# Two store counters for expert results, and one ring of five PSUM banks for scores, keys and maxima

### What is the reference?

```python
def _L1_attn_ref(h_t, ...):          # 8 heads, latent width 32, rotary part 32
    c_q = h_t @ W_DQ + b_DQ
    c_kv = h_t @ W_DKV + b_DKV
...
    scores = jnp.einsum('bhsd,bhtd->bhst', q, k) * scale
    attn = jax.nn.softmax(scores, axis=-1)
    o = jnp.einsum('bhst,bhtd->bhsd', attn, v_c)
    return o @ W_O + b_O

def _L1_ffn_ref(tokens, gate_w, gate_b, w1, b1, w2, b2):    # 8 experts, 2 of them a token, hidden width 512
    logits = jnp.einsum('btd,ed->bte', tokens, gate_w) + gate_b
    weights, expert_ixs = jax.lax.top_k(logits, K)
    weights = jax.nn.softmax(weights, axis=1)
...
    for e in range(E):
        h = jax.nn.relu(jnp.einsum('btd,fd->btf', tokens, w1[e]) + b1[e])
        y = jnp.einsum('btf,df->btd', h, w2[e]) + b2[e]
        results = results + gate_per_expert[..., e:e + 1] * y
    return results

    x = x + 0.5 * _L0_ffn_ref(_layernorm(x), ...)
    x = x + _L0_attn_ref(_layernorm(x), ...)
    x = x + 0.5 * _L0_ffn_ref(_layernorm(x), ...)
    x = x + 0.5 * _L1_ffn_ref(_layernorm(x), ...)
    x = x + _L1_attn_ref(_layernorm(x), ...)
    x = x + 0.5 * _L1_ffn_ref(_layernorm(x), ...)
```

### What was edited?

- The results of experts are counted by two semaphores, one for even and one for odd tiles. GpSimd waits for the stores of two tiles before instead of the last; empty rows are sent to one of two spare regions by the parity of the tile.
- SyncE loads the weights of the first two tiles of a pass before it waits for all scatters; the table of tiles is made right after the last positions, and its running sum over experts is one product and one reduction.
- The combine of the first item of the attention moves from GpSimd to VectorE. The set-up of the attention waits for the last results of the matmuls instead of their stores.
- In the attention the ring has five banks (0, 1, 2, 3, 7) and holds scores, turned scores, keys and rows of maxima, in the order of issue.
- The values' matmuls are issued at the quarter 2 (first of a group) or 1, the sums at quarter 3 as before. The side program does the latent keys' matmul three slots later and the first division one slot earlier.
- Some SBUF tiles are allocated in another order.

```diff
-NRES = NPLACE + TS
+NRES = NPLACE + 2 * TS
+NOWHERE = 2 ** 20
...
-RING_BANKS = (1, 2, 3, 7)
+RING_BANKS = (0, 1, 2, 3, 7)
...
         if _t == 0 and key_at(_u) is not None:
-            shared_at.append((0, H1 * _b + key_at(_u)))
+            tile_at.append((2, H1 * _b + key_at(_u)))
         if _t == 3 and rows_at(_u) is not None:
-            shared_at.append((1, NQ * _b + rows_at(_u)))
+            tile_at.append((3, NQ * _b + rows_at(_u)))
+def ring_bank(kind, k):
+    return RING_BANKS[tile_n[kind, k] % RING]
...
+        y_out = [sem(f"y_out{odd}") for odd in range(2)]
...
+        def results_out(n):
+            return 16 * T * (n // 2 + 1)
...
             for r in range(2):
                 sp.wait_ge(table_ready, r + 1)
+                def all_scattered(k):
+                    sp.wait_ge(scattered[k], 128 * len(range(k, NB, NL)) * (r + 1))
+                if r == 0:
+                    all_scattered(0)
+                for j in range(2):
+                    load_weights(r, j)
                 for k in range(NL):
-                    done = [b for b in range(NB) if b % NL == k]
-                    sp.wait_ge(scattered[k], 128 * len(done) * (r + 1))
+                    all_scattered(k)
                 for j in range(NT):
-                    load_tile(r, j)
-                sp.wait_ge(y_out, 16 * T * NT * (r + 1))
+                    if j >= 2:
+                        load_weights(r, j)
+                    load_rows(r, j)
+                for n in ((r + 1) * NT - 1, (r + 1) * NT - 2):
+                    sp.wait_ge(y_out[n % 2], results_out(n))
...
                     pool.wait_ge(yt_ready, n + 1)
-                    if n > 0:
-                        pool.wait_ge(y_out, 16 * T * n)
+                    if n >= 2:
+                        pool.wait_ge(y_out[n % 2], results_out(n - 2))
                     for t in range(T):
                         nc.gpsimd.indirect_dma_start(
                             out=yrow,
                             out_offset=bass.IndirectOffsetOnAxis(ap=goal[:, n % TRING, t:t + 1], axis=0),
-                            in_=yt[:, n % 2, t, :], in_offset=None).then_inc(y_out, 16)
+                            in_=yt[:, n % 2, t, :], in_offset=None).then_inc(y_out[n % 2], 16)
...
             def side(b):                                   # GpSimd
                 yield from idle(LEAD - 25)
-                pool.wait_ge(gathered[b % 2], 32 * (b // 2 + 1))
+                if b > 0:
+                    pool.wait_ge(gathered[b % 2], 32 * (b // 2 + 1))
...
             def side(b):                                   # TensorE
                 mm(ps[0:3 * DC, SIDE, :], flat(wdq), mlane.xnT).then_inc(cq_psum, 1)
-                yield from idle(3)
+                yield from idle(6)
                 pe.wait_ge(cqT_ready, b + 1)
...
-                yield from idle(6 + POST_AT - LEAD + 7)
+                yield from idle(3 + POST_AT - LEAD + 7)
...
             def main(b, u, t):                             # TensorE
-                def ring_free(n):
+                def ring_free(tile):
+                    n = tile_n[tile]
                     if n >= RING:
                         kind, k = tile_at[n - RING]
-                        pe.wait_ge((nm_ready, p_ready)[kind], k + 1)
+                        pe.wait_ge((nm_ready, p_ready, ks_ready, mrow_ready)[kind], k + 1)
+                    return RING_BANKS[n % RING]
...
                 if t == 0 and key_at(u) is not None:
                     h = key_at(u)
-                    shared_free((0, H1 * b + h))
...
-                    mm(ps[0:KS, 0, :], qk[:, h, :], kT[:, a, :]).then_inc(kh_psum, 1)
+                    bank = ring_free((2, H1 * b + h))
+                    mm(ps[0:KS, bank, :], qk[:, h, :], kT[:, a, :]).then_inc(kh_psum, 1)
...
-                if t == 3 and values_at(u) is not None:
+                if values_at(u) is not None and t == (2 if values_at(u)[1] == 0 else 1):
                     q, k = values_at(u)
                     pe.wait_ge(p_ready, H1 * T * b + (q * T + k + 1) * HQ)
...
                     for i in range(HQ):
                         mm(ps[DC * i:DC * (i + 1), 4, :], ckt[:, a, k, :], PT[:, k % 2, i, :], k == 0, k == T - 1)
+                if t == 3 and values_at(u) is not None:
+                    q, k = values_at(u)
                     for i in range(HQ):
                         m = mm(ps[DC * i:DC * (i + 1), 5, :], ones[:, 0:DC], PT[:, k % 2, i, :], k == 0, k == T - 1)
                     m.then_inc(pv_psum, 1)
...
                     if n >= TRING:                         # VectorE, expert pass
-                        dve.wait_ge(y_out, 16 * T * (n - TRING + 1))
-                    nc.vector.tensor_copy(goal[:, n % TRING, :], xt[:, n % TRING, :, D].bitcast(U32))
+                        dve.wait_ge(y_out[n % 2], results_out(n - TRING))
+                    nc.vector.tensor_tensor(goal[:, n % TRING, :], xt[:, n % TRING, :, D].bitcast(U32),
+                                            place[:, 2 * NB + 1 + n % 2, :], ALU.min)
...
                     if n >= 2:
-                        dve.wait_ge(y_out, 16 * T * (n - 1))
+                        dve.wait_ge(y_out[n % 2], results_out(n - 2))
                     nc.vector.tensor_copy(flat(yt[:, n % 2]), ps[:, 6 + n % 2, :]).then_inc(yt_ready, 1)
...
             def attention_setup():
-                dve.wait_ge(y_out, 16 * T * NT)
+                dve.wait_ge(yT_ready, NT)
...
             def side(b):                                   # VectorE
                 yield from idle(LEAD - 20)
+                if b == 0:
+                    dve.wait_ge(gathered[0], 32)
+                    combine(0, gy[:, 0]).then_inc(combined, 3)
...
-                yield
+                yield from idle(3)
                 dve.wait_ge(ckt_psum, b + 1)
...
-                yield from idle(5 + 41)
+                yield from idle(3 + 40)
                 divide(b, 0)
-                yield from idle(POST_AT - LEAD - 40)
+                yield from idle(POST_AT - LEAD - 39)
                 divide(b, 1)
```

More of the change, by code:

```diff
@@ L128 @@
 tile_at = []
-shared_at = []
 for _s, _items in main_slots():
@@ L162 @@
 C_FOUR = C_BASE + E
-NCONST = C_FOUR + 2 * NCMP
+C_TRI = C_FOUR + 2 * NCMP
+NCONST = C_TRI + E * E
 DELTA_W = 2 * TOPK
@@ L221, in constants @@
     c[:, C_FOUR:C_FOUR + 2 * NCMP] = np.tile(np.eye(2 * NCMP), (CT, 1))
+    c[:, C_TRI:C_TRI + E * E] = np.tri(E).reshape(-1)
     return c
@@ L276, in build @@
         full = sb("full", [P, E, CAP // TS])
-        jump = sb("jump", [P, E])
+        jump, upto_e = sb("jump", [P, E]), sb("upto_e", [P, E, E])
         after, hop = sb("after", [P, NT, E]), sb("hop", [P, NT, E])
-        place = sb("place", [P, NB * 2 + 1, T], U32)
+        place = sb("place", [P, NB * 2 + 3, T], U32)
         tabf, tab = sb("tabf", [P, 2, NT]), sb("tab", [P, 2 * NT], I32)
@@ L381, in build @@
             wt, bcol = sb("wt", [P, TRING, WCOLS], F32R), sb("bcol", [P, TRING, FC + 1])
-            xt, yt = sb("xt", [P, TRING, T, RW]), sb("yt", [P, 2, T, D])
-            goal = sb("goal", [P, TRING, T], U32)
+            xt = sb("xt", [P, TRING, T, RW])
             xTh, xTl = sb("xTh", [P, 2, S], F32R), sb("xTl", [P, 2, S], F32R)
-            hf, hh, hl = sb("hf", [P, 2, S]), sb("hh", [P, 2, FC, S], F32R), sb("hl", [P, 2, FC, S], F32R)
+            hf = sb("hf", [P, 2, S])
+            yt, goal = sb("yt", [P, 2, T, D]), sb("goal", [P, TRING, T], U32)
             yT = sb("yT", [P, 2, S])
+            hh, hl = sb("hh", [P, 2, FC, S], F32R), sb("hl", [P, 2, FC, S], F32R)
         with ExitStack() as scope:
+            ks, cqs = sb("ks", [KS, 2, H1, S], F32R), sb("cqs", [KS, 2, 3, S], F32R)
+            kT = sb("kT", [P, 2, S])
+            inv0, off, onum = sb("inv0", [P, S]), sb("off", [P, S]), sb("onum", [P, S])
+            gy = sb("gy", [P, 2, 2, T, D])
+            oT = sb("oT", [P, NQ, S])
+            cqT, cqR = sb("cqT", [3 * DC, S]), sb("cqR", [3 * DC, S], F32R)
+            kR = sb("kR", [KS, S], F32R)
+            ckt = sb("ckt", [P, 2, T, DC])
+            nm = sb("nm", [P, 2, NQ, T, HQ])
+            PT = sb("PT", [P, 2, HQ, S])
             mlane, glane = Lane("m_", bank=SIDE), Lane("g_", bank=SIDE)
@@ L391, in build @@
             glane.xn_again = sb("g_xn_again", [P, T, RW])[:]
[L392 to L400, removed]
         with ExitStack() as scope:
@@ L440, in build @@
             sem("pTs_psum"), sem("pTs_ready"))
-        comb_psum, comb_ready, o_psum, bo_ready = (sem("comb_psum"), sem("comb_ready"), sem("o_psum"),
-                                                   sem("bo_ready"))
+        comb_psum, comb_ready, o_psum, bias_ready = (sem("comb_psum"), sem("comb_ready"), sem("o_psum"),
+                                                   sem("bias_ready"))
         lg_psum, pm_ready, pm_psum, dg_ready, nm1_ready = (sem("lg_psum"), sem("pm_ready"), sem("pm_psum"),
@@ L453, in build @@
```

(77 more changed lines are left out.)

3 lines of the change are left out of this document (removed).

### Where does the old version spend its time?

The page is one execution under the profiler, slowest core; times in us unless marked ns, Lnnn a source line. Parts: engine busy times, 40 slices in busy tenths (PEclk is TensorE's granted clock), DMA queues, the critical chain, the costliest instruction groups (busy, mean ns, idle before and its releaser), DMA issues.

```text
span 1654.2 us, 20320 instructions
## 1 busy us (share of the span) xinstructions
PE 1251.0 (76%) x6546; PEld 811.7 (49%) x6546; DVE 976.1 (59%) x3210; ACT 654.6 (40%) x1473; POOL 452.1 (27%) x520
## 2 busy tenths in 40 slices
PE   4778787887888754888827978888888796488880
PEld 2556565665666543666603333333333343366660
DVE  3666867767666443666627566657556563366654
ACT  1232332422323213666603544444445443366660
POOL 1133022010220221444543124132242012144551
PEclk9768897988989766999958989989989897699995
DMA  9843920000000004555310000000000000455535
GB/s 331 294 136 127 370 73 14 1 14 1 14 14 1 14 13 160 200 196 192 131 54 13 13 14 13 21 19 13 1 13 14 1 14 13 157 201 198 192 133 166
DMA packets 79369, 147.07 MB, mean 89 GB/s; under 512 B 15616, under 2 KB 41120, under 8 KB 73248
## 3 DMA queue, kind: packets, MB, share of 16 engines
q1 hardware_dynamic: 69280, 125.25, 22.2%
q0 software_dynamic: 9984, 20.53, 3.6%
HBM read 80.41 MB, written 65.34 MB: 88 GB/s over the span
## 4 chain that ended last, share of the span: by engine, by line
PE 57%; DVE 23%; issue 7%; ACT 5%; DMA 4%; POOL 3%; SPq 1%; POOLq 0%; DVEq 0%; ACTq 0%
PE ps L702 51%; PE ps L705 6%; DVE nm L1851 3%; POOL yrow L663 2%; DMA yrow<-yt,goal 2%; ACT light_arena L1182 1%; DVE light_stats L1392 1%; DVE light_arena L1415 1%; DVE light_arena L1453 1%; POOL xrow L632 1%; DVE ks L1859 1%; ACT light_arena L1145 1%; DVE light_arena L1417 1%; DMA gz<-yrow 1%; DVE oT L1795 1%
## 5 line engine op out<-in xcount | busy, mean ns | idle before, releaser
L1851 DVE TENSOR_REDUCE nm<-ps 128x1 f32<-128x512 f32 x256 | 172.4, 687 | 176.0 <-PE ps L702 175.2
L663 POOL DMA_INDIRECT yrow<-yt,goal x184 | 181.0, 984 | 235.0 <-DMA yrow<-yt,goal 125.0
L1324 ACT ACTIVATE PT<-ps 128x512 f32<-128x512 f32 x256 | 147.8, 595 | 222.1 <-PE ps L702 221.6
L1729 DVE TENSOR_TENSOR hl<-hf,hh 128x512 fp32r<-128x512 f32 x184 | 129.1, 701 | 107.2 <-ACT hh L1241 104.1
L1234 ACT ACTIVATE hf<-ps,bcol 128x512 f32<-128x512 f32 x184 | 126.7, 688 | 119.7 <-PE ps L702 68.7
L702 PE MATMUL ps<-xTh,wt 128*128 128x512 f32 x368 | 131.0, 438 | 49.8 <-issue 46.7
L702 PE MATMUL ps<-ks,cqs 102*128 102x512 f32 x256 | 127.3, 503 | 9.2 <-DVE ks L1859 8.4
L702 PE MATMUL ps<-cqs,ks 102*128 102x512 f32 x256 | 119.3, 473 | 7.4 <-ACT cqs L1335 4.1
L702 PE MATMUL ps<-hh,wt 128*128 128x512 f32 x368 | 117.9, 402 | 0.0
L702 PEld LDWEIGHTS ps<-ks,cqs 102*128 102x128 f32 x256 | 51.8, 202 | 97.3 <-issue 67.9
L702 PEld LDWEIGHTS ps<-pA,light_arena 128*128 128x128 f32 x512 | 78.8, 223 | 41.0 <-issue 30.8
(11 more groups left out here) (324 smaller groups left out, 2489.5 us busy)
## 6 DMA issues: line engine op xcount, KB each, us to landing
wt<-wsplit SPq DMA_DIRECT2D x46, 1024.0 KB, 4.9
xrow<-empty SPq DMA_DIRECT2D x2, 16770.0 KB, 50.6
xt<-xrow SPq DMA_DIRECT2D x46, 258.0 KB, 4.6
wsplit<-split SPq DMA_DIRECT2D x16, 512.0 KB, 2.9
stage<-in_w_dram SPq DMA_DIRECT2D x16, 256.0 KB, 3.6
gy<-yrow SPq DMA_DIRECT2D x16, 256.0 KB, 3.3
gz<-yrow SPq DMA_DIRECT2D x16, 256.0 KB, 4.9
yrow<-yt,goal POOLq DMA_INDIRECT x184, 3.6
```

What stands on the lines that cost most here:

```text
L663: nc.gpsimd.indirect_dma_start(out=yrow, out_offset=bass.IndirectOffsetOnAxis(ap=goal[:, n % TRING, t:t + 1], axis=0), in_=yt[:, n % 2, t, ...
L1324: nc.scalar.activation(PT[:, k % 2, t, :], ps[:, RING_BANKS[tile_n[1, n] % RING], :], ACT.Exp).then_inc(p_ready, 1)
L1729: nc.vector.tensor_tensor(hl[:, n % 2, c, :], hf[:, k % 2, :], hh[:, n % 2, c, :].bitcast(F32), ALU.subtract).then_inc(hl_ready, 1)
L1851: nc.vector.tensor_reduce(nm[:, a, h // HQ, t, h % HQ:h % HQ + 1], ps[:, RING_BANKS[tile_n[0, n] % RING], :], X, ALU.max, negate=True).the ...
```

### How fast was the old version?

| what | value |
|---|---|
| median of three runs | 1658.82 us (1653.46 to 1662.57) |
| the profiled execution, its own time | 1656.0 us |
| its span in the profile | 1654.2 us |
| TensorE busy | 1251.0 us, 76% |
| VectorE busy | 976.1 us, 59% |
| ScalarE busy | 654.6 us, 40% |
| GpSimd busy | 452.1 us, 27% |
| mean granted TensorE clock | 0.866 of full speed |
| chain that ended last, by engine | PE 57%, DVE 23%, issue 7%, ACT 5%, DMA 4%, POOL 3% |

### What did the forecast say?

The prediction took result stores to hold back the expert passes, with TensorE the limit once two tiles are in flight, and TensorE waits to slow the attention; 40 + 6 + 5 + 18 = 69 us, from 1659 to 1590 us, range 1565 to 1618.

### What happened to the run time?

Change in run time: +5.4%.

The kernel takes 1741.84 us (median of four runs, 1739.89 to 1750.44) against 1656.14 us (median of four runs of the kernel before, one more than the three ahead of the prediction): a ratio of 1.0539, with a 95% interval of 1.0501 to 1.0577. It is 5.4% slower, where 1590 us were forecast. The profiled execution took 1739.89 us, with a span of 1738.3 us and a mean granted clock of 0.839.

The account below looks back on a forecast made before the run.

Parts of the forecast that it names:

- the ring of five banks: Attention: part of the 17.6 us TensorE waited for keys before turning maxima in the shared bank, within the 18 us gain.
- a way to the other side: Attention: held keys stall the tile five places on, losing 77 us; kernel ends at 1667 us; chance of slower 0.02.
- The sum: Whole kernel: gains of 40 + 6 + 5 + 18 = 69 us, from 1659 to 1590 us.
- the price of 1.2 us: Attention: stall per held key, about half the mean wait of 2.2 us, at all 64 keys.
- The prediction's bad case: Attention: each held key stalls a later tile 1.2 us, 77 us lost, kernel at 1667 us; chance of slower 0.02.
- The two counters: Expert passes: two tiles in flight make TensorE the limit, about 0.9 us per tile, 20 us a pass, 40 in all.
- The early weights: Start of each expert pass: first row load, 3.99 us long, freed of its company; 3 us a pass, 6 us.
- The first combine on VectorE: First combine, moved from GpSimd: 4.68 us of products and two additions behind them shrink by an estimated 5 us.
- The attention's side program: Attention: three more slots hide 18.1 us of query-bias waits; with key waits, less the values' give-back, 18 of 36 us.

### Why was the prediction wrong?

**The main cause: the ring of five banks costs 89 to 101 us.** The kernel lost 86 us (1656.1 to 1741.8), the attention alone 107. With the ring alone put into the old kernel the attention took 676.4 us instead of 575.7; with the ring alone taken out of the new one it took 594.1 us instead of 682.8. The prediction took the common ring as a gain of part of the 17.6 us that transposes of the maxima waited in the old shared bank. The danger, each key stalling the tile five places on, it saw and priced at 1.2 us a key, 77 us in all and 1667 us for the kernel, but only as a way to the other side with a chance of 2%. That mechanism is what happened. A score's bank is free after one row maximum of 0.69 us. A key's bank passes through three engines: in one case of the timeline its matmuls started at 1045.76 us, ScalarE had rounded it by 1048.12, and VectorE split it only from 1051.14 to 1051.88, behind two row maxima and a layernorm's statistics. Where scores and turned scores alternate, the fifth tile after the key of a step is a score or a turned score of its last quarter, and VectorE was to split the key in the third: TensorE met the held bank 55 times for 64 keys, 78.7 us, 1.4 us each. The step that failed is the weighing: the sum has no term for the key's hold, and the case that happened got a chance of 2%. Both orders are in the code, and where VectorE's split stands in its queue could be read beside the tile that waits for it. That the price of 1.2 us, a guess from another wait, came near the 1.4 was luck.

**The size of the loss: the waits, and as much again in the clock.** The prediction's bad case counted waits alone. With the ring undone in the new kernel as the comparison, the ring added 57.4 us of TensorE waits for keys (29.5 us without the ring, 86.9 with it, in the attention). Another 45.1 us came as running time: the same 2168 matmuls were busy for 515.9 us at a mean granted clock of 0.80, and for 470.8 us at 0.85 with the ring undone. In the old kernel the ring alone did the same: 450.6 us at 0.88 became 497.0 us at 0.81. That the clock can account for it is an estimate from these means: a mean of 0.80 between the levels 1.00 and 0.50 is 273 of 682.7 us at the lower one, a mean of 0.85 is 178 of 594.1 us, and half of the 95 us between them, some 47 us, is the most that running at half the clock can add. In one wait, TensorE standing still for 3.03 us, the granted clock fell from 1.00 to 0.50, the 1.2 GHz level, for some 7 us, and eight matmuls of the sums took 1.94 us there, where eight such had taken 1.06 us before the wait at the 2.4 GHz level. Some other waits shrank by 13 us meanwhile (for the routing's maxima from 28.0 to 19.8, for the maxima's diagonal from 9.8 to 4.8), which brings the sum of 57.4, 45.1 and -13.2 us, 89.3, close to the 88.7 us measured. The Trainium skill, page "TensorE: Matmul & The Clock Gate", section "A second HAM failure mode: psum-queue depth-cycling", tells of a bf16 kernel that cycles through PSUM banks and whose short idle times between groups of matmuls let the clock swing between its two levels; this case's traces agree, by the fall from 0.85 to 0.80 when the ring alone is changed.

**VectorE's order is part of the hold.** With the ring of five kept and only the split moved ahead of the quarter's row maxima, the kernel took 1690.5 instead of 1741.8 us, and the matmuls waited 53.6 instead of 86.9 us for keys. The Trainium skill, page "TensorE: Matmul & The Clock Gate", section "Architectural detail: the array is 16× 32×32, not 1× 128×128" says that VectorE's queue is strictly first in, first out; the traces agree, since in the 3.03 us wait the split did not pass the maxima ahead of it, though ScalarE had finished its part 3.0 us before. With the ring undone all waits for keys were 29.5 us and the attention 594.1 us, against 643.0 with the exchange, so this one exchange does not save the common ring.

**The two counters: the right mechanism, half the size.** The forecast was 20 us a pass from letting two tiles' stores be in flight, after which TensorE would be the limit: 0.9 us a tile, of the 1.03 between 8.06 and 7.03. GpSimd's wait for stores fell from 42.8 to 0.9 us in 110 us, and the passes went from 201.6 and 200.2 us to 191.4 and 190.9 (187.1 and 189.0 with the ring undone, where the passes are written the same, so a few us vary from one execution to the next). The step that failed is that TensorE becomes the limit. The forecast missed the next buffer in line: VectorE may write a tile's places of rows only when the stores of four tiles before have landed, and the low part of the next rows stands behind that in its queue. VectorE waited 11.3 us so in 110 in the kernel before, where it could be read, and still 5.9 in the kernel after, and TensorE went from tile to tile in 7.61 us, between the 8.06 of before and the 7.03 of an unstopped step. With eight instead of four such buffers, and the ring undone, the step was 7.05 us and both passes took 179.2 us: 21 to 22 us a pass less than before.

**The early weights: 2 us instead of 6.** The forecast was 3 us a pass from freeing the first row load of its company. That load fell from 3.99 to 2.69 us in the second pass, 1.3 us, and the weights now run beside the last scatter, which took 4.84 us to land where it had taken 2.29. From the scatter's issue to the rows' landing it is 8.3 us against 9.2 in the second pass, and 8.4 against 9.6 in the first.

**The first combine on VectorE: right.** From the last store's landing to the statistics of the first item it went from 11.3 us (842.7 to 854.0) to 6.4 (831.2 to 837.6), 4.9 us where 5 were forecast. This gain lies in the attention's stretch.

**The attention's side program: forecast as a gain of 18 us, it was a loss without the ring.** With keys and maxima put back into a bank of their own the attention still took 594.1 us instead of 575.7, although the moved combine gains 4.9 us of it: the rest lost some 23 us. The wait for the query's bias, 18.9 us, did go. But the first division of an item, one slot earlier, stood in VectorE's queue waiting for ScalarE's inverse (19.7 us at nine places, 6.6 at two before), and the routing's maxima stood behind it: TensorE waited 28.0 us for them instead of 10.2. With the division put back that slot the wait was 10.1 us again and the attention took 572.4 us. The wait for the division's result rose at the same time from 22.1 to 35.3 us (16.7 in the kernel before), and 16.3 us of the gain are busy time of TensorE, at a granted clock of 0.88 instead of 0.85. Of the forecast 18 us nothing is left: the 3.3 us between 572.4 and 575.7 are less than the combine's 4.9, and two profiles with the same attention program differ by as much (594.1 and 589.2 us). That the values' earlier quarter asks for the division's result sooner is a likely reason, but the quarter was not put back by itself.

### What carries over to other kernels?

A ring of buffers can be held up by its longest holder: before two kinds of tile share one, write down for each the engines that it passes through and the place of the last one in that engine's queue, and compare it with the issue of the tile a ring's length on. Here one more bank gained nothing, since the long-held keys took their turns in it. Price a new TensorE wait with the clock that it costs as well as its own length: here 57 us of waits brought another 45 us. When one wait of a pipeline is taken away, look for the buffer that the next engine reuses; its wait may already stand in the list, as VectorE's 11.3 us did here. When an instruction is moved up in an in-order queue, look at what it now makes wait.

### What did the runs show that was not expected?

Sixty waits of at most 3.0 us, spread over the attention, went with a mean granted clock of 0.80 instead of 0.85, and just behind one of them eight matmuls took 1.94 us, where eight such had taken 1.06. And 2 MB of weights loaded early did not hide behind the last scatter: the scatter's landing went from 2.29 to 4.84 us. In every kernel with the early weights it was 4.6 to 5.3 us, in the two without them 2.3 to 2.5; the early weights were not put back by themselves.
